# Fused cross-attention block on one core: LayerNorm gains moved behind the transposes, layer 1 kept with channels on partitions

## The chip, the cores and the metric

The kernel runs on one core of one Trainium2 chip. The metric is the device time of one execution in microseconds (us); lower is better.

The engines are called PE (TensorE: matmuls, PEld its weight loads), DVE (VectorE), ACT (ScalarE), POOL (GpSimd) and SP (SyncE, which here only issues DMAs). Each engine works through its own instructions in order; a semaphore wait holds everything behind it on that engine.

## What is computed

32 sequences go through two layers. Widths: D = 256 channels, S = 256 tokens, 77 context tokens, 16 heads of 16.

```python
# layer 0
qkv = x @ w_attn + b_attn
self = softmax(causal(q k^T / 4)) v ; cross = softmax(q ck^T / 4 + mask) cv   # ck, cv from the context
a = 0.5 * (self @ w_oproj + b_oproj + cross @ w_oproj + b_oproj)
n = ln(x + a) * ln1_g + ln1_b
m = gelu(n @ w_fc + b_fc) @ w_mproj + b_mproj
h = ln(n + m) * ln2_g + ln2_b
# layer 1: Q = h, K = V = context
attn = softmax(h @ ctx^T / 16)
X = h + attn @ ctx
out = relu(X @ W1.T + b1) @ W2.T + b2 + X
```

## The kernel before

One loop body holds four sequences at different stages; the code calls them c (oldest), a, b and q. For a the body computes row scores and their maxima, then softmax numerators and the products with v; for b it projects q and k and splits them into three bf16 parts; for q it projects k early; for c it runs the "tail": output projection, first norm, MLP, second norm and the whole of layer 1. The body is written out by hand as one list of steps for each engine (`body` under each engine's block), so that order is the schedule. Two bodies make one pass of a hardware loop of 14 passes; the first four and the last three bodies are written out.

Between the projection of b and its scores one body later lies a round trip through DRAM, because the bf16 parts have to be laid out on other partitions (`stack`). Its steps, in this order:

- DVE rounds `qk_f` to the high part (L951, `qk_hi`); this stands in DVE's list behind all 18 row maxima of a.
- POOL subtracts (L1062, `qk_r`, signal `qk_rest`).
- DVE rounds the rest (L954, `qk_mid`).
- POOL subtracts again (L1069, `qk_low`). Ahead of it in POOL's list stands the tail's `nb = n1 + b_m` (L1066).
- SP issues one DMA of `qk_p` to `parts_scratch` and, when it has landed, ten DMAs into `stack`. PE's next body begins with `row_scores(0)` (L443), which waits for them (`stack_in`).

Behind the first five score banks PE does `output_projection` (L527 with `wo`), into a PSUM bank, `gc[1]`, that DVE empties when it writes the previous sequence's `o_sb` (L1009).

The tail keeps tokens on partitions for both norms, for `x2` (the X above) and for the output. Since matmuls contract over partitions, `n1`, `h1` and `x2` are each transposed on PE (four 128x128 transposes, L520) and copied out by ACT (`nT`, `hT`, `x2T`; L750, L755). A norm is: DVE statistics, POOL's `rstd` by a power, meanwhile on DVE `layer_scale` (subtract the mean, times gamma; L918), then `layer_out` (times rstd, plus beta; L925). In layer 1, ACT writes the numerators `p2` and their sums `den2`, PE transposes `p2` (L601) right behind `products(1)` (L423) of a, ACT copies `p2T`, PE multiplies with the context (L608, `products2`), DVE divides by the sums and adds `h1` (L987), PE transposes `x2`, and `relu_in` (L576) and `relu_out` (L527 with `w2s`) follow.

## Time and profile before

| | |
|---|---|
| median of 3 runs | 1742.85 us (1740.36 to 1749.65) |
| profiled execution, its time | 1751.06 us |
| its span | 1749.3 us |
| mean granted TensorE clock | 0.956 of full speed |
| PE busy | 1574.7 us (90%) |
| DVE busy | 1004.0 us (57%) |
| ACT busy | 712.9 us (41%) |
| POOL busy | 503.4 us (29%) |

Busy time counts the stretches in which an engine executes at least one instruction. The span divided over 32 sequences is about 54.7 us each, which includes the bodies before the first tail and after the last scores.

### The profile page before, as it was taken

The numbers are of one execution on the slowest core, as the hardware profiler recorded it, in microseconds if no ns is written. First come the engines' busy times: TensorE is split into PE (matmuls) and PEld (weight loads), VectorE is DVE, ScalarE is ACT, GpSimd is POOL, SyncE is SP. The second block draws the span as 40 slices with busy tenths as digits, with TensorE's granted clock in tenths as the row PEclk, the third lists the DMA queues.
The fourth block names the chain that finished last, engine by engine and source line by source line (L and its number), as shares of the span: only waits on it lengthen the run. The fifth ranks groups of instructions, "written<-read, shape, count | busy, mean of one in ns | idle before, by whom it ended". The sixth has DMA issues, their size and how long they took to land.

```text
span 1749.3 us, 34403 instructions
## 1 busy us (share of the span) xinstructions
PE 1574.7 (90%) x11872; PEld 1196.4 (68%) x11904; DVE 1004.0 (57%) x2155; ACT 712.9 (41%) x1505; POOL 503.4 (29%) x620
## 2 busy tenths in 40 slices
PE   4579999999899998999999998999989899899886
PEld 2467767777677776767677776777767677777655
DVE  4356655666665565665566665556556456566541
ACT  0223445443344543344444434454334454334342
POOL 1222233232233322223323322332222332222320
PEclk7789999999999999999999999999999999999997
DMA  4835555334555543555543455554345554255500
GB/s 85 163 60 66 87 79 73 70 71 60 84 87 70 80 72 61 66 86 86 64 76 72 73 65 88 78 73 73 65 60 87 76 76 74 61 66 79 80 8 6
DMA packets 149677, 127.18 MB, mean 73 GB/s; under 512 B 12009, under 2 KB 124105, under 8 KB 149321
## 3 DMA queue, kind: packets, MB, share of 16 engines
q1 hardware_dynamic: 149576, 125.62, 46.8%
q8 instruction: 90, 1.47, 0.5%
q14 instruction: 11, 0.08, 0.0%
HBM read 87.14 MB, written 37.35 MB: 71 GB/s over the span
## 4 chain that ended last, share of the span: by engine, by line
issue 36%; PE 28%; DMA 16%; POOL 12%; SPq 4%; DVE 3%; ACT 2%; POOLq 0%; ACTq 0%; DVEq 0%
DMA stack<-parts_scratch 12%; PE gc_bank L555 7%; PE gc_bank L543 4%; POOL pf L1052 4%; PE ga_bank L543 4%; DMA parts_scratch<-qk_p 4%; PE ga_bank L508 3%; SPq L325 3%; PE gc_bank L527 2%; POOL qk_p L1069 2%; SPq L321 2%; PE score_bank L447 1%; POOL n L1082 1%; POOL xb L1087 1%; PE score_bank L463 1%
## 5 line engine op out<-in xcount | busy, mean ns | idle before, releaser
L891 DVE TENSOR_REDUCE mx<-score_bank 128x2 f32<-128x512 f32 (+3 forms) x576 | 350.5, 650 | 164.6 <-PE score_bank L447 86.0
L724 ACT ACTIVATE pf<-score_bank 128x512 f32<-128x512 f32 (+1 forms) x640 | 346.8, 596 | 89.0 <-PE score_bank L398 79.3
L555 PE MATMUL gc_bank<-wm,hid 128*128 128x256 f32 x1024 | 261.4, 388 | 0.0
L735 ACT ACTIVATE qk_f<-ga_bank,bqk 128x256 f32<-128x256 f32 (+1 forms) x192 | 71.2, 422 | 440.9 <-PE ga_bank L508 433.4
L849 DVE STREAM_TRANSPOSE tu<-o_bank 128x512 f32<-128x512 f32 x128 | 91.8, 717 | 211.4 <-PE o_bank L423 211.4
L1062 POOL TENSOR_TENSOR qk_r<-qk_f,qk_p 128x1178 f32<-128x1178 f32 x32 | 77.5, 2423 | 430.8 <-DVE qk_p L951 430.8
L555 PEld LDWEIGHTS gc_bank<-wm,hid 128*128 128x128 f32 x1024 | 182.2, 190 | 21.8
L423 PE MATMUL o_bank<-pf,vx 128*32 128x256 f32 (+2 forms) x3072 | 168.1, 349 | 4.2 <-issue 4.2
L443 PE MATMUL score_bank<-causal,identb 128*128 128x256 bf16 x256 | 79.9, 312 | 96.4 <-DMA stack<-parts_scratch 56.5
L1052 POOL TENSOR_SCALAR_AFFINE_SELECT pf<-pf 128x512 f32<-128x512 f32 x256 | 157.7, 641 | 0.0
L1059 POOL TENSOR_TENSOR rstd<-ve,half_pow 128x2 f32<-128x2 f32 x32 | 27.9, 872 | 408.2 <-DVE ve L913 408.2
L508 PE MATMUL ga_bank<-xTs,wqk 128*128 128x256 f32 x512 | 132.3, 393 | 9.9 <-DMA bqk<-in_b_qk 6.8
L543 PE MATMUL gc_bank<-nT,wfc 128*128 128x256 f32 x512 | 134.5, 397 | 0.7 <-ACT nT L750 0.7
L543 PE MATMUL ga_bank<-nT,wfc 128*128 128x256 f32 x512 | 130.9, 389 | 0.0
L423 PEld LDWEIGHTS o_bank<-pf,vx 128*32 128x32 f32 (+1 forms) x3072 | 82.5, 110 | 58.2 <-issue 36.0
L1043 POOL TENSOR_TENSOR ptick<-ptick 128x1 f32<-128x1 f32 x128 | 24.9, 195 | 322.4 <-ACT pf L724 322.3
L443 PEld LDWEIGHTS score_bank<-causal,identb 128*128 128x128 bf16 x256 | 28.8, 113 | 124.4 <-issue 100.2
L744 ACT ACTIVATE hid<-gc_bank,bfc 128x256 f32<-128x256 f32 x128 | 53.7, 471 | 146.7 <-PE gc_bank L543 146.5
L447 PE MATMUL score_bank<-stack 98*128 98x256 bf16 x512 | 113.3, 315 | 0.0
L508 PEld LDWEIGHTS ga_bank<-xTs,wqk 128*128 128x128 f32 x512 | 96.2, 198 | 22.8 <-DMA bqk<-in_b_qk 6.8
L398 PE MATMUL score_bank<-stack 102*128 102x256 bf16 x512 | 99.0, 275 | 4.6 <-DMA stack<-mT 4.3
L744 ACT ACTIVATE hid<-ga_bank,bfc 128x256 f32<-128x256 f32 x128 | 53.8, 471 | 120.8 <-PE ga_bank L543 120.8
(103 smaller groups left out, 2682.9 us busy)
## 6 DMA issues: line engine op xcount, KB each, us to landing
stack<-parts_scratch SPq DMA_DIRECT2D x192, 166.5 KB
parts_scratch<-qk_p SPq DMA_DIRECT2D x32, 883.5 KB, 4.2
stack<-parts_scratch SPq DMA_DIRECT2D x32, 384.0 KB
xTs<-in_x_chan SPq DMA_DIRECT2D x32, 256.0 KB, 2.6
stack<-parts_scratch SPq DMA_DIRECT2D x32, 256.0 KB
xt<-in_x_tok SPq DMA_DIRECT2D x32, 256.0 KB
out<-o_sb SPq DMA_DIRECT2D x32, 256.0 KB, 2.0
stack<-parts_scratch SPq DMA_DIRECT2D x32, 128.0 KB
```

Of the source, the lines that this page charges most:

```text
L398: mm = nc.tensor.matmul(t[:, e * S:(e + 1) * S], st[0:ROWS, h, COL_K:COL_K + P], st[0:ROWS, h, COL_Q:COL_Q + S], start=first, stop=last, s ...
L423: mm = nc.tensor.matmul(u[BLK * j:BLK * (j + 1), dst:dst + width], vx[s.par][0:rows, blk, QH * q + j, :], pf[q][0:rows, src + j * width:sr ...
L443: nc.tensor.matmul(o[:, :, P:S], identb[:, :], causal[:, 0:2, :], start=True, stop=False, skip_group_check=True)
L447: mm = nc.tensor.matmul(o[:, a, :], st[0:R, h, COL_Q + P:COL_Q + S], st[0:R, h, COL_K:COL_K + S], start=False, stop=a == 1, skip_group_che ...
L508: mm = nc.tensor.matmul(ga[:, g * width:(g + 1) * width], wqk[:, k, which, g, :], src[s.par][:, k, :], start=g == 0 and k == 0, stop=k == ...
L543: mm = nc.tensor.matmul(dst[:, e * S:(e + 1) * S], wfc[:, k, f * P:(f + 1) * P], nT[:, k, :], start=e == 0 and k == 0, stop=k == KC - 1, s ...
L555: mm = nc.tensor.matmul(gc[1][:, t * D:(t + 1) * D], hid[:, f, t * P:(t + 1) * P], wm[:, f, :], start=f == 0 and t == 0, stop=f == FC - 1, ...
L724: nc.scalar.activation(dst[0:rows, col:col + 512], score_bank(S_BANKS + m)[0:rows, :], ACT.Exp, scale=HD ** -0.5).then_inc(t_done, 1)
L744: nc.scalar.activation(hid[:, f, :], (gc[0], ga)[j % 2][:, e * S:(e + 1) * S], ACT.Gelu_apprx_tanh, bias=bfc[:, f:f + 1]).then_inc(gelu_do ...
L849: v.transpose(tu[q // 2][:, q % 2, :, :].rearrange("p b r -> p (b r)"), ob[q % 2][:, :]).then_inc(tu_ready, 1)
L891: v.tensor_reduce(dst, src, AX_X, ALU.max, negate=True).then_inc(s_done, 1)
L1052: g.affine_select(out=d, in_=d, compare_op=ALU.is_ge, fill=0.0, base=0, pattern=[[0, QH], [1, P]], channel_multiplier=-1).then_inc(causal_ ...
```

## The change

- **Norms.** `layer_scale` is gone. `layer_out` waits for the mean and for `rstd` and does (y - mean) * rstd in one tensor_scalar for each 128 tokens. Gamma and beta come in later, when ACT empties the transposes: there channels lie on partitions, so they are a scale and a bias for each partition (`affine_from_gc0`, two instructions of 128x256 in place of one of 128x512).
- **The residual `nb`.** It needs gamma and beta by token too, so POOL now makes it in two steps, n1 * gamma and + (b_m + beta), with a wait between them (`nscaled`). b_m + beta is made once, ahead of the loop.
- **Layer 1.** DVE divides `p2` by its sums (new, 128x154) ahead of its transposes, which wait for that (`p2_scaled`). `products2` and `relu_out` swap the roles of their operands, so that the results have channels on partitions; counts and shapes of their matmuls stay. `x2T` is then one DVE addition (128x512, PSUM and SBUF); the four transposes of `x2` and ACT's copy of them are gone.
- **Output.** b2 is a bias for each partition: DVE writes `o_sb` with two instructions of 128x256 in place of one of 128x512; POOL's `x2b` is gone, and so is the small memset that told SP. The output array is turned on the host. `gc[1]` has four uses for each sequence and not five, so its counters go by 4.
- **Loads.** Three parameters that were broadcast over the partitions are now loaded as two columns each, and two (gamma and beta of the first norm) as both: 15 loads for 13, with fewer bytes.

```diff
@@ -353,7 +352,7 @@
                 if c:
-                    sp.wait_ge(o_ready, c.n + 1)
+                    sp.wait_ge(gc1_evac, 4 * c.n + 4)
                     sp.dma_start(out[c.n], o_sb[:, :, :]).then_inc(out_done[c.par], 16)
@@ -571,7 +570,7 @@
                 if f == 0:
-                    pe.wait_ge(gc1_evac, 5 * s.n + 4)
+                    pe.wait_ge(x2_ready, s.n + 1)
                 for k in range(KC):
@@ -595,7 +594,7 @@
             def numerator2_transposes(s):
-                pe.wait_ge(p2_ready, 2 * s.n + 2)
+                pe.wait_ge(p2_scaled, s.n + 1)
                 into_gc1(s, 2)
@@ -603,24 +602,21 @@
 
-                pe.wait_ge(gc1_evac, 5 * s.n + 3)
-                for t in range(TB):
-                    mm = nc.tensor.matmul(gc[0][:, t * D:(t + 1) * D], p2T[:, t * P:(t + 1) * P], ct[s.par][:, :],
-                                          start=t == 0, stop=True, skip_group_check=True)
+                pe.wait_ge(gc1_evac, 4 * s.n + 3)
+                for k in range(KC):
+                    mm = nc.tensor.matmul(gc[0][:, k * S:(k + 1) * S], ct[s.par][:, k * P:(k + 1) * P], p2T[:, :],
+                                          start=k == 0, stop=True, skip_group_check=True)
                 mm.then_inc(gc0_ready, 1)
 
-            def x2_transposes(s):
-                pe.wait_ge(x2_ready, 2 * s.n + 2)
-                into_gc1(s, 3)
-                transposes(x2, gc[1]).then_inc(gc1_ready, 1)
-
-            def relu_out(s, t):
-
-                if t == 0:
+            def relu_out(s, m):
+
+                if m == 0:
                     pe.wait_ge(relu_half, 2 * s.n + 2)
-                    into_gc1(s, 4)
-                mm = by_token(gc[1], r2T, w2s, t)
-                if t == TB - 1:
+                    into_gc1(s, 3)
+                for k in range(KC):
+                    mm = nc.tensor.matmul(gc[1][:, m * S:(m + 1) * S], w2s[:, k, m * P:(m + 1) * P], r2T[:, k, :],
+                                          start=m == 0 and k == 0, stop=k == KC - 1, skip_group_check=True)
+                if m == KC - 1:
                     mm.then_inc(gc1_ready, 1)
@@ -692,7 +688,6 @@
                 do(b, values, 2)
-                do(c, x2_transposes)
                 do(a, numerators, 3, (4,))
@@ -749,9 +744,17 @@
 
+            def affine_from_gc0(s, use, dst, gamma, beta):
+
+                act.wait_ge(gc0_ready, 5 * s.n + use)
+                for k in range(KC):
+                    ins = nc.scalar.activation(dst[:, k, :], gc[0][:, k * S:(k + 1) * S], ACT.Identity,
+                                               scale=gamma[:, k:k + 1], bias=beta[:, k:k + 1])
+                ins.then_inc(gc0_evac, 1)
+
             def from_gc1(s, use, dst, src):
 
-                act.wait_ge(gc1_ready, 5 * s.n + use)
+                act.wait_ge(gc1_ready, 4 * s.n + use)
                 nc.scalar.activation(dst, src, ACT.Copy).then_inc(gc1_evac, 1)
@@ -763,7 +766,7 @@
                 if c:
-                    from_gc0(c, 1, flat(nT), gc[0][:, :])
+                    affine_from_gc0(c, 1, nT, g1c, be1c)
                     gelu(c, 0)
@@ -782,13 +785,14 @@
                 if c:
-                    from_gc0(c, 2, flat(hT), gc[0][:, :])
+                    wait(act, x2_ready, c.n)
+                    affine_from_gc0(c, 2, hT, g2c, be2c)
                 if a:
                     exps(a, 1, (4,))
                     exps(a, 2, (0, 1))
                 if c:
                     act.wait_ge(nm_ready, c.n + 1)
-                    wait(act, gc1_ready, 5 * (c.n - 1) + 3)
+                    wait(act, gc1_ready, 4 * (c.n - 1) + 3)
                     wait(act, rden2_ready, c.n)
@@ -800,8 +804,6 @@
                     exps(a, 3, (0, 1, 2, 3))
-                if c:
-                    from_gc1(c, 4, flat(x2T), gc[1][:, :])
                 if a:
@@ -912,35 +914,31 @@
 
-            def layer_scale(s, src, gamma, ln):
-
-                for t in range(TB):
-                    v.scalar_tensor_tensor(scaled[:, t, :], src[:, t, :], mv[:, t, 0:1], gamma[:, :],
-                                           ALU.subtract, ALU.mult).then_inc(scaled_ready, 1)
-
-            def layer_out(s, dst, beta, ln, done):
-                dve.wait_ge(scaled_ready, 4 * s.n + 2 * ln + 2)
+            def layer_out(s, dst, src, ln, done):
+
+                dve.wait_ge(mv_ready, 4 * s.n + 2 * ln + 2)
                 dve.wait_ge(rstd_ready, 2 * s.n + ln + 1)
                 for t in range(TB):
-                    v.scalar_tensor_tensor(dst[:, t, :], scaled[:, t, :], rstd[:, t:t + 1], beta[:, :],
-                                           ALU.mult, ALU.add).then_inc(done, 1)
+                    v.tensor_scalar(dst[:, t, :], src[:, t, :], mv[:, t, 0:1], rstd[:, t:t + 1],
+                                    ALU.subtract, ALU.mult).then_inc(done, 1)
 
             def both(t):
                 return t[:, :, :].rearrange("p t d -> p (t d)")
 
+            def flat(t):
+                return t[:, :, :].rearrange("p k s -> p (k s)")
+
             def body(i, at):
                 c, a, b, q = seqs(i, at)
                 if a:
                     row_max(a, range(2, 5))
                 if c:
-                    dve.wait_ge(gc1_ready, 5 * c.n + 1)
+                    dve.wait_ge(gc1_ready, 4 * c.n + 1)
                     dve.wait_ge(xb_ready, c.n + 1)
                     v.tensor_tensor(both(y), gc[1][:, :], both(xb), ALU.add).then_inc(gc1_evac, 1)
-                    dve.wait_ge(gc1_evac, 5 * c.n + 1)
+                    dve.wait_ge(gc1_evac, 4 * c.n + 1)
                     layer_stats(c, y, 0)
-                    dve.wait_ge(mv_ready, 4 * c.n + 2)
-                    layer_scale(c, y, g1s, 0)
-                    layer_out(c, n1, be1s, 0, n_ready)
+                    layer_out(c, n1, y, 0, n_ready)
                 if a:
@@ -953,14 +951,12 @@
                 if c:
-                    dve.wait_ge(gc1_ready, 5 * c.n + 2)
+                    dve.wait_ge(gc1_ready, 4 * c.n + 2)
                     dve.wait_ge(nb_ready, c.n + 1)
                     v.tensor_tensor(both(z), gc[1][:, :], both(nb), ALU.add).then_inc(gc1_evac, 1)
-                    dve.wait_ge(gc1_evac, 5 * c.n + 2)
+                    dve.wait_ge(gc1_evac, 4 * c.n + 2)
                     layer_stats(c, z, 1)
-                    dve.wait_ge(mv_ready, 4 * c.n + 4)
-                    layer_scale(c, z, g2s, 1)
-                    layer_out(c, h1, be2s, 1, h_ready)
+                    layer_out(c, h1, z, 1, h_ready)
                 if b:
@@ -976,16 +972,19 @@
                     turned(a, 1)
-                    reciprocals(a, 0)
-                    normalized(a, 0)
                 if c:
                     dve.wait_ge(p2_ready, 2 * c.n + 2)
                     v.reciprocal(rden2[:, :], den2[:, :]).then_inc(rden2_ready, 1)
                     dve.wait_ge(rden2_ready, c.n + 1)
+                    r = rden2[:, :]
+                    rb = bass.AP(r.tensor, r.offset, [[TB, P], [1, TB], [0, SE]])
+                    v.tensor_tensor(p2[:, :, :], p2[:, :, :], rb, ALU.mult).then_inc(p2_scaled, 1)
+                if a:
+                    reciprocals(a, 0)
+                    normalized(a, 0)
+                if c:
                     dve.wait_ge(gc0_ready, 5 * c.n + 4)
-                    for t in range(TB):
-                        v.scalar_tensor_tensor(x2[:, t, :], gc[0][:, t * D:(t + 1) * D], rden2[:, t:t + 1], h1[:, t, :],
-                                               ALU.mult, ALU.add).then_inc(x2_ready, 1)
+                    v.tensor_tensor(flat(x2T), gc[0][:, :], flat(hT), ALU.add).then_inc(x2_ready, 1)
                 if a:
@@ -1003,12 +1002,12 @@
                 if c:
-                    dve.wait_ge(gc1_ready, 5 * c.n + 5)
-                    dve.wait_ge(x2b_ready, c.n + 1)
+                    dve.wait_ge(gc1_ready, 4 * c.n + 4)
                     wait(dve, out_done[1 - c.par], 16 * (c.half + c.par))
-                    v.tensor_tensor(both(o_sb), gc[1][:, :], both(x2b), ALU.add).then_inc(gc1_evac, 1)
-                    dve.wait_ge(gc1_evac, 5 * c.n + 5)
-                    v.memset(tick[:, 3:4], 0.0).then_inc(o_ready, 1)
+                    for m in range(KC):
+                        ins = v.scalar_tensor_tensor(o_sb[:, m, :], gc[1][:, m * S:(m + 1) * S], b2c[:, m:m + 1], x2T[:, m, :],
+                                                     ALU.add, ALU.add)
+                    ins.then_inc(gc1_evac, 1)
 
@@ -1037,6 +1036,7 @@
                 g.tensor_scalar(wo[:, :, :], wo[:, :, :], 0.5, None, ALU.mult).then_inc(wo_ready, 1)
+                g.tensor_tensor(bms[:, :], bms[:, :], be1s[:, :], ALU.add).then_inc(bm_ready, 1)
 
@@ -1062,8 +1062,11 @@
                     pool.wait_ge(n_ready, 2 * c.n + 2)
-                    wait(pool, gc1_evac, 5 * (c.n - 1) + 2)
-                    g.tensor_tensor(nb[:, :, :], n1[:, :, :], twice(bms), ALU.add).then_inc(nb_ready, 1)
+                    wait(pool, gc1_evac, 4 * (c.n - 1) + 2)
+                    pool.wait_ge(bm_ready, 1)
+                    g.tensor_tensor(nb[:, :, :], n1[:, :, :], twice(g1s), ALU.mult).then_inc(nscaled, 1)
+                    pool.wait_ge(nscaled, c.n + 1)
+                    g.tensor_tensor(nb[:, :, :], nb[:, :, :], twice(bms), ALU.add).then_inc(nb_ready, 1)
                 if b:
@@ -1076,20 +1079,16 @@
                     clear_masked(a, 3)
-                if c:
-                    pool.wait_ge(x2_ready, 2 * c.n + 2)
-                    wait(pool, gc1_evac, 5 * c.n)
-                    g.tensor_tensor(x2b[:, :, :], x2[:, :, :], twice(b2s), ALU.add).then_inc(x2b_ready, 1)
                 if a:
 
                     pool.wait_ge(tok_in[a.par], 48 * (a.half + 1))
-                    wait(pool, gc1_evac, 5 * (a.n - 1) + 1)
+                    wait(pool, gc1_evac, 4 * (a.n - 1) + 1)
                     g.tensor_tensor(xb[:, :, :], xt[a.par][:, :, :], twice(bos), ALU.add).then_inc(xb_ready, 1)
 
             run(pool, body, {0: before_xb, 1: before_tail})
 
 
-N_LOADS = 13
+N_LOADS = 15
 N_CONST_DMA = 2 * 2 + 1
```

POOL's list around `qk_low`, first body with a tail, before:

```order
L1059 TENSOR_TENSOR rstd<-ve,half_pow 128x2 [waits ve_ready]
L1062 TENSOR_TENSOR qk_r<-qk_f,qk_p 128x1178 [waits qk_hi]
L1066 TENSOR_TENSOR nb<-n,bms 128x512 [waits n_ready]
L1069 TENSOR_TENSOR qk_p<-qk_r,qk_p 128x1178 [waits qk_mid]
L1043 TENSOR_TENSOR ptick<-ptick 128x1 [waits t_done]
L1052 AFFINE_SELECT pf<-pf 128x4x128
L1052 AFFINE_SELECT pf<-pf 128x512
```

and after the change:

```order
L1059 TENSOR_TENSOR rstd<-ve,half_pow 128x2 [waits ve_ready]
L1062 TENSOR_TENSOR qk_r<-qk_f,qk_p 128x1178 [waits qk_hi]
L1067 TENSOR_TENSOR nb<-n,g1s 128x512 [waits bm_ready,n_ready]
L1069 TENSOR_TENSOR nb<-nb,bms 128x512 [waits nscaled]
L1072 TENSOR_TENSOR qk_p<-qk_r,qk_p 128x1178 [waits qk_mid]
L1043 TENSOR_TENSOR ptick<-ptick 128x1 [waits t_done]
L1052 AFFINE_SELECT pf<-pf 128x4x128
L1052 AFFINE_SELECT pf<-pf 128x512
```

Between `qk_r` and the second subtraction into `qk_p` there are two instructions where there was one, the second of them behind a wait.

DVE's list from `turned(1)` (`tu` from a PSUM bank) on, before (`x` is x2, `den` den2):

```order
L849 STREAM_TRANSPOSE tu<-o_bank 128x512 [waits pv_ready]
L854 RECIPROCAL rden<-tu 128x32 [waits tu_ready]
L862 TENSOR_TENSOR tu<-tu,rden 128x32x16 [waits rden_ready]
L983 RECIPROCAL rden<-den 128x2 [waits p2_ready]
L987 SCALAR_TENSOR_TENSOR x<-gc_bank,rden,h 128x256 [waits gc0_ready,rden2_ready]
L987 SCALAR_TENSOR_TENSOR x<-gc_bank,rden,h 128x256
L867 TENSOR_TENSOR att<-tu 128x2x8x16 [waits onorm_ready]
L993 TENSOR_TENSOR vx<-ga_bank,bvs 77x16x16 [waits v_ready]
```

and after (`p` is p2):

```order
L851 STREAM_TRANSPOSE tu<-o_bank 128x512 [waits pv_ready]
L977 RECIPROCAL rden<-den 128x2 [waits p2_ready]
L981 TENSOR_TENSOR p<-p,rden 128x154 [waits rden2_ready]
L856 RECIPROCAL rden<-tu 128x32 [waits tu_ready]
L864 TENSOR_TENSOR tu<-tu,rden 128x32x16 [waits rden_ready]
L987 TENSOR_TENSOR x2T<-gc_bank,hT 128x512 [waits gc0_ready]
L869 TENSOR_TENSOR att<-tu 128x2x8x16 [waits onorm_ready]
L992 TENSOR_TENSOR vx<-ga_bank,bvs 77x16x16 [waits v_ready]
```

The reciprocal of the sums moved up behind `turned(1)`, followed by the new scaling of `p2`.

PE's list from `products(1)` (o_bank) to `products2` (`ct`), before:

```order
L423 MATMUL o_bank<-pf,vx 32x256 [waits tu_ready,t_done,causal_done]
L423 MATMUL o_bank<-pf,vx 32x256 x3
L423 MATMUL o_bank<-pf,vx 32x128 x4
L423 MATMUL o_bank<-pf,vx 32x256 x4
L601 MATMUL gc_bank<-ident,p 77x128 [waits gc1_evac,p2_ready]
L601 MATMUL gc_bank<-ident,p 77x128
L406 MATMUL score_bank<-stack 77x256 [waits t_done]
L406 MATMUL score_bank<-stack 77x256
L398 MATMUL score_bank<-stack 128x256 [waits t_done]
L398 MATMUL score_bank<-stack 128x256
L608 MATMUL gc_bank<-ct,p2T 128x256 [waits gc1_evac]
```

and after:

```order
L422 MATMUL o_bank<-pf,vx 32x256 [waits tu_ready,t_done,causal_done]
L422 MATMUL o_bank<-pf,vx 32x256 x3
L422 MATMUL o_bank<-pf,vx 32x128 x4
L422 MATMUL o_bank<-pf,vx 32x256 x4
L600 MATMUL gc_bank<-ident,p 77x128 [waits gc1_evac,p2_scaled]
L600 MATMUL gc_bank<-ident,p 77x128
L405 MATMUL score_bank<-stack 77x256 [waits t_done]
L405 MATMUL score_bank<-stack 77x256
L397 MATMUL score_bank<-stack 128x256 [waits t_done]
L397 MATMUL score_bank<-stack 128x256
L607 MATMUL gc_bank<-p2T,ct 128x256 [waits gc1_evac]
```

PE's transposes of `p2` stand at the same place and wait for DVE's scaling, no longer for ACT's exponentials.

## Rows read from the trace of the kernel before

**Rows 1.** The page, part 1: busy time, share of the span, instructions.

```profile
PE 1574.7 (90%) x11872; PEld 1196.4 (68%) x11904; DVE 1004.0 (57%) x2155; ACT 712.9 (41%) x1505; POOL 503.4 (29%) x620
```

**Rows 2.** Waits of PE from 150 to 1690 us: total, times, longest.

```profile
PE score_bank L443 <- issue: 34.9, 8, 4.9
PE score_bank L443 <- DMA stack<-parts_scratch: 28.5, 17, 2.4
...
PE score_bank L443 <- DVE mx L891: 2.4, 5, 0.5
```

**Rows 3.** The chain that ended last, 850 to 960 us: start, length, what.

```profile
848.85 4.23 DMA parts_scratch<-qk_p
...
858.32 14.46 DMA stack<-parts_scratch
872.78 2.96 issue
```

**Rows 4.** Timeline, 944 to 953 us: start, length, engine, instruction [idle before, releaser].

```profile
944.26 0.77 DVE L951 CAST qk_p<-qk_f 128x1178 bf16<-128x1178 f32 x1
...
945.11 2.42 POOL L1062 TENSOR_TENSOR qk_r<-qk_f,qk_p 128x1178 f32<-128x1178 f32 x1 [12.39 <-DVE qk_p L951]
...
947.48 1.28 POOL L1066 TENSOR_TENSOR nb<-n,bms 128x512 f32<-128x512 f32 x1
947.56 1.83 DVE L954 CAST qk_p<-qk_r 128x1178 bf16<-128x1178 f32 x1 [2.54 <-POOL qk_r L1062]
...
949.47 2.27 POOL L1069 TENSOR_TENSOR qk_p<-qk_r,qk_p 128x1178 bf16<-128x1178 f32 x1 [0.71 <-DVE qk_p L954]
...
951.88 0.39 SPq L352 DMA_DIRECT2D parts_scratch<-qk_p  x1
```

**Rows 5.** DVE's two roundings by line: shortest, median, longest in ns.

```profile
L951 DVE CAST qk_p<-qk_f x32: 764/768/775, 23.2 to 1616.3; 128x1178 bf16<-128x1178 f32 x32
L954 DVE CAST qk_p<-qk_r x32: 775/1824/1830, 26.6 to 1619.6; 128x1178 bf16<-128x1178 f32 x32
```

**Rows 6.** Timeline, 900 to 956 us, start of a body: columns as in rows 4.

```profile
927.03 0.67 DVE L1009 TENSOR_TENSOR o_sb<-gc_bank,n 128x512 f32<-128x512 f32 x1
...
927.76 1.99 PE L527 MATMUL gc_bank<-wo,attT 128*128 128x256 f32 x8
```

**Rows 7.** Timeline, 900 to 956 us, around the transposes of `p2`.

```profile
913.26 1.29 PE L423 MATMUL o_bank<-pf,vx 128*32 128x256 f32 x24
...
914.48 0.44 PE L601 MATMUL gc_bank<-ident,p 128*77 128x128 f32 x2
914.62 0.72 DVE L849 STREAM_TRANSPOSE tu<-o_bank 128x512 f32<-128x512 f32 x1 [1.40 <-PE o_bank L423]
...
914.84 1.23 POOL L1052 TENSOR_SCALAR_AFFINE_SELECT pf<-pf 128x512 f32<-128x512 f32 x2
```

**Rows 8.** Groups by line: form, count | busy us, mean ns of one | idle before.

```profile
L987 DVE SCALAR_TENSOR_TENSOR x<-gc_bank,rden,h 128x256 f32<-128x256 f32 x64 | 28.0, 480 | 6.8 <-PE gc_bank L608 3.2
...
L867 DVE TENSOR_TENSOR att<-tu 128x256 f32<-128x256 f32 x64 | 26.9, 420 | 1.1
...
L520 PE MATMUL gc_bank<-ident,x 128*128 128x128 f32 x128 | 19.8, 278 | 1.5 <-DVE x L987 1.5
...
L983 DVE RECIPROCAL rden<-den 128x2 f32<-128x2 f32 x32 | 4.9, 152 | 0.8 <-ACT p L794 0.8
```

**Rows 9.** Waits of PE's weight loads, whole span: total, times, longest.

```profile
PEld gc_bank L520 <- DVE n L925: 12.0, 22, 4.4
```

**Rows 10.** Timeline, 931 to 945 us: ACT's biased copies and the first norm's end.

```profile
931.52 0.84 ACT L735 ACTIVATE qk_f<-ga_bank,bqk 128x256 f32<-128x256 f32 x2 [8.76 <-PE ga_bank L508]
...
932.82 0.88 DVE L925 SCALAR_TENSOR_TENSOR n<-scaled,rstd,be1s 128x256 f32<-128x256 f32 x2 [0.27 <-POOL rstd L1059]
...
934.44 0.60 ACT L750 ACTIVATE nT<-gc_bank 128x512 f32<-128x512 f32 x1 [0.34 <-PE gc_bank L520]
...
935.40 1.08 PE L543 MATMUL gc_bank<-nT,wfc 128*128 128x256 f32 x4
```

More of the change, by code:

```diff
@@ L155, in build @@
         rstd = sb("rstd", [P, TB])
-        scaled = sb("scaled", [P, TB, D])
         n1 = sb("n1", [P, TB, D])
@@ L169, in build @@
         p2T = sb("p2T", [SE, S])
-        x2 = sb("x2", [P, TB, D])
         x2T = sb("x2T", [P, KC, S])
-        x2b = n1
         r2T = sb("r2T", [P, KC, S])
-        o_sb = sb("o_sb", [P, TB, D])
+        o_sb = sb("o_sb", [P, KC, S])
         scb = [bank(f"score_bank{n}") for n in range(SC_BANKS)]
@@ L335, in body @@
                 if a:
-                    wait(sp, gc1_ready, 5 * (a.n - 1))
+                    wait(sp, gc1_ready, 4 * (a.n - 1))
                     wait(sp, xb_ready, a.n - 1)
@@ L513, in into_gc1 @@
             def into_gc1(s, use):
-                wait(pe, gc1_evac, 5 * s.n + use)
+                wait(pe, gc1_evac, 4 * s.n + use)
             def transposes(src, dst):
@@ L1144 @@
         "be1": L0_xattn_ln1_b,
-        "g2": L0_xattn_ln2_g,
-        "be2": L0_xattn_ln2_b,
+        "g1_col": columns(L0_xattn_ln1_g),
+        "be1_col": columns(L0_xattn_ln1_b),
+        "g2_col": columns(L0_xattn_ln2_g),
+        "be2_col": columns(L0_xattn_ln2_b),
         "w1T": chunks(np.asarray(L1_xattn_W1).T),
@@ L1149 @@
         "w2T": chunks(np.asarray(L1_xattn_W2).T),
-        "b2": L1_xattn_b2,
+        "b2_col": columns(L1_xattn_b2),
     }
```

26 lines of the change are left out of this document (14 added, 12 removed).

## The prediction, as it stood before the changed kernel ran

> **What bounds the kernel now.** I read the page's busy times first. PE is busy 90% of the span [rows 1], so the first guess is that PE sets the time and that four transposes less for each sequence are a gain. The waits of PE say otherwise. Between 150 and 1690 us PE waited 30 times, once for each body, ahead of the body's first score bank (L443) [rows 2]: 17 times for the DMA into `stack`, 1.7 us each, 8 times for something the view calls "issue", 4.4 us each, and only 5 times for DVE, half a microsecond. The view's other lines are a fraction of that. So PE has been idle when a body starts in nearly every one of them: it finished the old body earlier than it could begin the new one.
>
> The chain of waits shows what it waited for [rows 3]: the write of `qk_p` to DRAM, 4.23 us, then the issues and the reads into `stack`, the last of which lands 14.46 us after the last issue. In this body another 2.96 us follow in which PE has its data and does not start; these are the "issue" cases, 8 of the 13 jumps back of the hardware loop, and they too are counted from the landing, 872.78 us. In a plain body PE starts as soon as the data have landed. The cycle that sets the period is therefore: landing, first score banks, `output_projection`, the other scores (with the tail's matmuls between them), the last maximum, DVE `qk_hi`, POOL, DVE, POOL `qk_low`, DMA, landing. What lies between `qk_low` and the landing on PE, so the whole of layer 1, has 1.7 us to spare in a plain body.
>
> The timeline shows the links from `qk_hi` to the DMA [rows 4]: DVE 944.26, POOL `qk_r` 945.11 to 947.53, POOL `nb` 947.48 to 948.76, DVE `qk_mid` 947.56 to 949.39, POOL `qk_low` 949.47 to 951.74, DMA issued at 951.88. There is no slack in it but 0.71 us of POOL between `nb` and `qk_low`. The rounding that yields `qk_mid` takes 1.82 us in the median, while the other rounding of the same shape takes 0.77, and its own shortest case 0.775 [rows 5]. The long one runs exactly while POOL makes `nb`, and it ends 0.63 us after `nb` does. I read this as DVE being held up by POOL's instruction until that one ends.
>
> The Trainium skill says the same (SBUF — State Buffer, the section with the diagram of the ports): the pair of ports that DVE and GpSimd share is taken for a whole instruction and the other blocks fully. By that rule a second `nb` instruction delays `qk_mid` or is delayed by it, never beside it; the rows agree for the first one.
>
> **The change, part by part.**
>
> *Second instruction for `nb` (POOL).* It is a 128x512 addition like today's, 1.28 us [rows 4], ahead of `qk_low` in POOL's list. The multiplication takes the place of today's `nb`, to 948.76. Then either DVE's rounding gets in first (948.76 to 949.39, as today) and the addition follows, to about 950.66: `qk_low` starts 1.19 us later than 949.47. Or the addition goes first, to about 950.1 with a semaphore hop, and the rounding ends at 950.75: 1.35 us later. If DVE and POOL did not hold each other up, `qk_low` would start at 950.1, 0.65 later. I take 1.3. All of it is on the cycle; queued behind are `qk_low`, SP's write and its ten DMAs, PE's next body. `nb` itself is needed only 5 us later.
>
> *Output in two instructions (DVE).* `o_sb` runs at 927.03 for 0.67 us and `output_projection` starts at 927.76, right behind it, since it needs the bank [rows 6]. The new form (PSUM, a scalar for each partition, SBUF, 128x256) is that of L987: 28.0 us over 32 pairs, 0.88 a pair [rows 8]. Against 0.67 that is +0.2 us for `output_projection`, on the cycle; bounds 0.1 (PE had barely finished its own scores) and 0.25.
>
> *Norms.* `layer_scale` ran while POOL made `rstd`, so its removal alone gives nothing. `layer_out` comes 0.27 us after `rstd` and takes 0.88 us for two [rows 10]. The trace has no tensor_scalar of 128x256; it lies between 0.88 (no faster) and about 0.4 (the unhindered rounding's 0.77 us for 1178 columns, scaled to 512, plus overhead). `n1` is thus up to 0.45 us earlier. PE's weight loads waited for `n1` 22 times, 12.0 us in all of which 4.4 in one [rows 9], so at most 0.35 us a body comes back. Against it stands ACT: two copies of 128x256 take 0.84 us, one of 128x512 takes 0.60, +0.24; `nT` would be ready at 935.3 and `up` started at 935.40 [rows 10], so it is only just covered, and eats part of an earlier start. I take a gain of 0.15, between 0 and 0.35. `h1` and `hT` lie behind `qk_low` and count only for PE's spare time.
>
> *p2 scaled ahead of its transposes.* PE's `products(1)` starts at 913.26 and the transposes at 914.48 without a gap. DVE's `turned(1)` must wait for those products, 914.62 to 915.34 [rows 7]; behind it now come the reciprocal (0.15) and the scaling (128x154, under the 0.42 of 128x256 [rows 8], I take 0.3). That ends at 915.9 if POOL leaves DVE alone, and at 916.3 if DVE is held until POOL's selects on `pf` are done at 916.07 [rows 7]. So PE, in order, stands still 1.5 to 1.9 us in each body, with the next scores, `products2` and all of layer 1 behind it. This is a new wait on the busiest engine.
>
> *x2.* Gone: four transposes, 19.8 us over 32, 0.6 us of PE [rows 8], and ACT's copy, 0.60 us like that of `nT` [rows 10], of which nothing waited on PE, as `products(2)` lay between. `relu_in` does not wait for `x2T`: the addition is done before values, scores and `products(2)` are. POOL's `x2b` (1.28 us) was off every chain. `products2` and `relu_out` keep their counts and shapes: nothing.
>
> PE's tail thus becomes 0.9 to 1.3 us longer. It ends before the landing in a plain body with 1.7 us to spare, and the landing itself moves by 1.3: no cost. In the 5 bodies where PE or DVE decided, the tail's +0.9 to +1.3 takes the place of the landing's +1.3, which is nearly the same sum. DMA traffic, SP's order and the loads at the start cost nothing: the weights are issued a whole body ahead of the first tail.
>
> **Sum.** For each body 1.3 + 0.2 - 0.15 = 1.35 us, over 30 bodies that have both a tail and a next projection: 40 us. The last two sequences run without cover, as a chain of latencies; there the pair of x2 (0.88), transposes (0.6) and copy (0.6) give way to reciprocal moved, scaling 0.3, one addition of some 0.7, and 0.24 twice at ACT: about 1 us saved. Total +39 us. The profiled execution would be 1749.3 + 39 = 1788 us of span. It stood 8 us above the median of the runs (1751.06 for 1742.85), so the median becomes 1742.85 + 39 = **1782 us**. With the bounds of each term, (0.65 or 1.19 to 1.35) + (0.1 to 0.25) - (0.35 to 0), the blocked case spans 0.95 to 1.6 a body, 1770 to 1790, and the unblocked one 0.4 to 0.9, 1754 to 1769.
>
> **The rivals.**
>
> - *PE is the bound after all (faster).* If bodies started when PE gets free, 0.6 us a body less would count, and `n1`'s 0.15: 30 x 0.75 = 22 us, 1720, provided the wait for p2's scaling were hidden. It would need zero idle time at L443, and that was under 0.6 us in 5 of 30 bodies only. It decides once the landing comes before PE is done. A weaker form, in which `nb`'s second step costs nothing and the rest cancels, gives 1743.
> - *PE's new wait decides (slower).* If PE's tail grew by more than the 1.7 us spare plus the landing's 1.3, so by over 3 us, PE would set the start. 1.9 us of waiting less 0.6 does not reach it; the granted clock could fall to half behind such a wait, and another 1.7 us of slower work would bring the growth to 3.0, at the edge. With 0.7 us a body on top: 1803.
> - *The jump back of the loop.* 8 of 13 cost some 3 us behind the landing [rows 3]. If a shorter PE list makes them all cheap, 24 us come back: 1758; if all 13 are dear, 15 us more: 1797. PE's list shrinks by only some 20 instructions of about 1500 in a pass.
>
> The Trainium skill (Runtime: NRT & Kernel Launch, Instruction fetch mechanics) says that a taken branch whose target is not in the window of fetched pages has to fetch it by DMA before going on. By it the pause stays while the loop starts at the same place in a page; no row shows the place.
>
> **Chances.** The forecast (blocked, 1770 to 1790) 0.62; unblocked on the same cycle, 1754 to 1769, 0.10; PE's new wait or dearer jumps, above 1790, 0.12; cheaper jumps, near 1758, 0.05; gains and losses cancel, near 1743, 0.05; faster 0.06. A range from 1756 to 1798 leaves out no more than 2 in 10. The measurement tells about 0.5% from no change, 9 us: faster 0.06, same 0.06, slower 0.88.
>
> **What would show it.** In the trace of the changed kernel: two `nb` groups of 1.27 us each on POOL; the stretch from `qk_hi`'s end to `qk_low`'s end 8.0 us long (945.03 to 951.74 before, 6.7); PE's waits at L443 again for the DMA, about as long; a new PE wait of 1.5 to 1.9 us for DVE `p`; the o_sb pair at 0.88 us; x2's transposes gone. I am wrong if L443's waits shrink to nothing, if `qk_low` starts no later behind `qk_hi`, or if the issue pauses change in number.

## The result, and the profile after

The changed kernel is slower, by less than was predicted: 1757.4 us median over 21 runs (1751.46 to 1771.46) against 1745.72 for the kernel before (21 runs), ratio 1.007, 95% interval 1.005 to 1.0091. Two later sessions gave 1.0087 (1.0054 to 1.012) and 1.0194 (1.0158 to 1.023). The forecast was +39 us; the first comparison shows +12. The profiled execution has a span of 1770.7 us against 1749.3, +21, but it was slower (1772.46 us) than any of the 21 runs, so it shows where time goes and not how much in the median.

PE's waits in the kernel after, 150 to 1710 us (total, times, longest), stand against [rows 2]:

```profile
PE gc_bank L600 <- DVE p L981: 42.7, 30, 1.8
PE score_bank L442 <- DMA stack<-parts_scratch: 21.9, 13, 2.2
PE gc_bank L526 <- DVE o_sb L1008: 8.9, 28, 0.4
PE score_bank L442 <- DVE mx L893: 8.4, 17, 0.6
```

The wait for p2's scaling is there, 1.4 us a body; so is that of `output_projection` for `o_sb`, 0.3 us. In 13 of the 30 bodies PE waits for the landing. In the other 17 it goes from the old body into the new one without a wait: the data had landed, and PE itself was late. The 17 waits for DVE (`mx`) do not start a body. They stand about 1.6 us into it, ahead of the fourth score bank, as here:

```profile
985.68 0.28 PE L442 MATMUL score_bank<-causal,identb 128*128 128x256 bf16 x1
...
987.21 0.28 PE L442 MATMUL score_bank<-causal,identb 128*128 128x256 bf16 x1 [0.35 <-DVE mx L893]
```

In the kernel before PE was late in 5 of 30 bodies, those with the DVE wait of [rows 2]; in four of them an "issue" pause at the products (L423, 4.2 us in all) had held it up in the old body. The line that is missing is the one that led [rows 2]: no wait at the first score bank is named "issue", where there were 8 with 34.9 us.

The instruction queue went with them. The page before and the page after say (packets, MB, share):

```profile
q8 instruction: 90, 1.47, 0.5%
q8 instruction: 18, 0.29, 0.1%
```

In the trace after, these 18 all lie before 250 us or after 1613 us. From the second pass of the loop on nothing is fetched, and no jump costs anything. In the trace before, the other 72 packets lie in the eight passes that begin with a pause, nine in each; PE started those passes 2.6 to 3.1 us behind the landing, 23 us in all. Mostly it was every second jump; why the others were spared no run shows.

The stretch that [rows 4] show, in a body of the kernel after, on POOL:

```profile
953.87 2.42 POOL L1062 TENSOR_TENSOR qk_r<-qk_f,qk_p 128x1178 f32<-128x1178 f32 x1 [12.61 <-DVE qk_p L949]
956.25 1.27 POOL L1067 TENSOR_TENSOR nb<-n,g1s 128x512 f32<-128x512 f32 x1
957.59 1.68 POOL L1069 TENSOR_TENSOR nb<-nb,bms 128x512 f32<-128x512 f32 x1
959.23 2.27 POOL L1072 TENSOR_TENSOR qk_p<-qk_r,qk_p 128x1178 bf16<-128x1178 f32 x1
```

and on DVE:

```profile
953.02 0.77 DVE L949 CAST qk_p<-qk_f 128x1178 bf16<-128x1178 f32 x1
956.32 1.83 DVE L952 CAST qk_p<-qk_r 128x1178 bf16<-128x1178 f32 x1 [2.53 <-POOL qk_r L1062]
```

From `qk_hi`'s end (953.79) to the end of `qk_low` (961.50) it is 7.7 us, against 6.7 before: the second step costs 1.0 (the median of all bodies says the same). The rounding slipped in between the two `nb` instructions; the second then lasted 1.68 us in place of 1.27, in which it first waited for DVE. So each of the two engines was held up by the other's instruction here: DVE 1.83 us for a rounding that takes 0.77, and POOL 1.68 for 1.27.

PE's tail comes in two speeds. A quick one (body at 623 us):

```profile
659.88 0.44 PE L600 MATMUL gc_bank<-ident,p 128*77 128x128 f32 x2 [1.24 <-DVE p L981]
660.16 0.39 PE L405 MATMUL score_bank<-stack 102*77 102x256 bf16 x2
...
660.80 1.13 PE L607 MATMUL gc_bank<-p2T,ct 77*128 77x256 f32 x4
...
667.98 1.99 PE L617 MATMUL gc_bank<-r2T,w2s 128*128 128x256 f32 x8
```

and a slow one (body at 1040 us):

```profile
1077.59 0.71 PE L600 MATMUL gc_bank<-ident,p 128*77 128x128 f32 x2 [1.74 <-DVE p L981]
1078.10 0.63 PE L405 MATMUL score_bank<-stack 102*77 102x256 bf16 x2
...
1078.95 1.91 PE L607 MATMUL gc_bank<-p2T,ct 77*128 77x256 f32 x4
...
1088.65 1.99 PE L617 MATMUL gc_bank<-r2T,w2s 128*128 128x256 f32 x8
```

The same instructions take 0.63 in place of 0.39 us and 1.91 in place of 1.13 right behind the wait, and the last group starts 11.06 us behind the first in place of 8.10. The windows view has the mean granted clock of the two stretches, as a share of full speed, in its third-last column:

```profile
659.00:671.70 12.70, 10.06 (x88) 6.84 (x88) 6.93 (x15) 4.49 (x10) 3.91 (x6) 1.00 1.03 89
1077.00:1090.00 13.00, 12.41 (x86) 8.54 (x87) 5.15 (x11) 4.45 (x9) 2.97 (x5) 0.74 0.94 78
```

Full speed is 2.4 GHz, its other level 1.2; the second stretch began at the lower one. Time at the lower level is called half clock below. Such a body is 53.4 us long (1040.2 to 1093.6), a quick one 51.4 (623.0 to 674.4). Eight of the 28 bodies between 156 and 1617 us took 52.9 to 53.7 us, and in all of them PE had finished the old body only after the data had landed, or within 0.1 us of it.

Half clock fell into 18 of the 30 tails. PE then reached the end of the old body some 1.7 us later in 13 of them and some 3.0 us later in 5. All 17 bodies that PE began late are among the 18. They began up to 1.8 us behind the landing, where a body that waits for it begins 0.13 us behind; beyond that the 17 lost 10.7 us in sum. The same count over the changed kernel's profiles in the two later sessions gives 1.6 us (8 late bodies) and 21.3 us (20).

The wait for the scaling is 1.24 to 1.32 us in some bodies and 1.73 to 1.81 in others; half clock followed on either kind in some bodies and not in others. In a body with the longer one DVE's scaling stands behind POOL's selects:

```profile
972.46 1.22 POOL L1052 TENSOR_SCALAR_AFFINE_SELECT pf<-pf 128x512 f32<-128x512 f32 x2
972.88 0.12 DVE L977 RECIPROCAL rden<-den 128x2 f32<-128x2 f32 x1
973.04 0.82 DVE L981 TENSOR_TENSOR p<-p,rden 128x154 f32<-128x154 f32 x1
...
973.91 0.45 PE L600 MATMUL gc_bank<-ident,p 128*77 128x128 f32 x2 [1.74 <-DVE p L981]
```

It took 0.82 us and ended just behind the selects (973.68).

### The profile page after: what moved, and what is told of

Its sections match the earlier page's. It is cut to its first block, busy times and chain, and to the rows that moved or that the text cites. A ratio compares the mean times of both kernels' runs of the same rounds, so it can differ in the third digit from the quotient of the medians.

```text
span 1770.7 us, 33892 instructions
## 1 busy us (share of the span) xinstructions
PE 1583.2 (89%) x11744; PEld 1194.0 (67%) x11776; DVE 946.0 (53%) x2027; ACT 726.5 (41%) x1537; POOL 508.6 (29%) x621
## 4 chain that ended last, share of the span: by engine, by line
PE 47%; issue 24%; DMA 10%; POOL 7%; DVE 6%; SPq 3%; ACT 3%; DVEq 0%; POOLq 0%; ACTq 0%
PE gc_bank L554 9%; DMA stack<-parts_scratch 8%; PE gc_bank L542 5%; PE ga_bank L507 5%; PE ga_bank L542 5%; PE o_bank L422 4%; PE gc_bank L526 3%; DMA parts_scratch<-qk_p 2%; POOL pf L1052 2%; SPq L324 2%; PE score_bank L397 2%; PE gc_bank L575 2%; PE ga_bank L487 2%; PE score_bank L462 1%; PE score_bank L405 1%
## 5 line engine op out<-in xcount | busy, mean ns | idle before, releaser
L1059 POOL TENSOR_TENSOR rstd<-ve,half_pow 128x2 f32<-128x2 f32 x32 | 22.6, 705 | 404.4 <-DVE ve L915 404.4
L442 PE MATMUL score_bank<-causal,identb 128*128 128x256 bf16 x256 | 72.1, 282 | 62.2 <-DMA stack<-parts_scratch 49.4
L397 PE MATMUL score_bank<-stack 102*128 102x256 bf16 x512 | 104.2, 287 | 4.6 <-DMA stack<-mT 4.3
L542 PEld LDWEIGHTS gc_bank<-nT,wfc 128*128 128x128 f32 x512 | 91.3, 193 | 21.2 <-ACT nT L751 12.2
L405 PE MATMUL score_bank<-stack 102*77 102x256 bf16 x512 | 102.3, 293 | 0.4
```

Source lines behind the costliest of these rows:

```text
L397: mm = nc.tensor.matmul(t[:, e * S:(e + 1) * S], st[0:ROWS, h, COL_K:COL_K + P], st[0:ROWS, h, COL_Q:COL_Q + S], start=first, stop=last, s ...
L405: mm = nc.tensor.matmul(t[0:SE, e * S:(e + 1) * S], st[0:ROWS, h, COL_C:COLS], st[0:ROWS, h, COL_Q:COL_Q + S], start=first, stop=last, ski ...
L542: mm = nc.tensor.matmul(dst[:, e * S:(e + 1) * S], wfc[:, k, f * P:(f + 1) * P], nT[:, k, :], start=e == 0 and k == 0, stop=k == KC - 1, s ...
```

## The experiments

The ratios are to the kernel before, on the same chip in the same session; the code cuts are shortened. There were three sessions, each on another chip: (1) both padded kernels, p2 scaled early, one `nb` instruction; (2) the changed kernel, late `nb` in it and in the kernel before, both moves at once; (3) the shortened kernel before, all three moves, p2 scaled early again, the changed kernel again. The changed kernel does not stand in session 1, and it had 1.007 in the first comparison (a session of its own), 1.0087 in session 2 and 1.0194 in session 3. A time from session 1 can be set against it only within that spread.

**Where did the jumps' pauses go?** Three kernels. The first lengthens PE's code inside the loop:

```diff
+def pads(count):
+    for _ in range(count):
+        nc.tensor.matmul(gc[1][:, 511:512], identb[:, :], identb[:, 0:1], start=True, stop=True, ...)
 def numerator2_transposes(s):
-    pe.wait_ge(p2_scaled, s.n + 1)
     into_gc1(s, 2)
+    pads(6)            # only in the loop's bodies
+    pe.wait_ge(p2_scaled, s.n + 1)
```

> The changed kernel with six one-column matmuls (with their weight loads, 12 PE instructions) in each body inside the hardware loop, placed where PE waits for p2's scaling. A pass of the loop then has 1648 PE instructions, as before the change (1645), against 1624. Theory A (the change made the pass short enough that PE's code is not fetched again, which took away 8 pauses of 3 us behind the landing): pauses of about 3 us named issue come back in 6 to 13 of the 13 jumps, the instruction queue has 60 packets or more instead of 18, time 20 to 35 us above the changed kernel's 1757, so 1777 to 1792, ratio 1.018 to 1.027. Rival B (the pauses went because PE now reaches the jump later, relative to the DMA): no pauses, 18 packets, time within 4 us of 1757.

Measured: 1780.46 us, ratio 1.0265 (1.0212 to 1.0318). Its page has 63 instruction packets, and its waits between 150 and 1710 us have the old line again:

```profile
PE gc_bank L607 <- DVE p L988: 30.8, 30, 1.3
PE score_bank L442 <- DMA stack<-parts_scratch: 24.7, 19, 2.3
PE score_bank L442 <- issue: 23.1, 5, 5.3
```

Five pauses and not six or more, but the packets (18 and nine for each of five passes) and the line are as theory A has them. The time is in its range, and above the changed kernel's in each session, by 0.7 to 1.9%; how much of that the padding costs is open, since the changed kernel did not run beside it. The profiled execution was the quickest of its six: its span of 1767.3 us is below that of the changed kernel's first profile. The 24 instructions run inside the wait for p2, which got shorter (30.8 for 38.2 to 42.7 us).

The second has the same instructions once, ahead of the loop:

```diff
-    pads(6)            # only in the loop's bodies
+    pads(12)           # only in the first body with a tail
```

> The changed kernel with twelve one-column matmuls (24 PE instructions) once, in the first body with a tail, ahead of the hardware loop; the loop keeps its 1624 instructions but starts 24 instructions later in PE's code. Theory A in the form that the length of a pass decides: nothing comes back, within 3 us of 1757, 18 packets. Theory A in the form that the place decides (a pass that reaches into one more page of code is fetched again): pauses and packets as with the padding in the loop, 1777 to 1792. Rival B: nothing.

Measured: 1779.78 us, ratio 1.0233 (1.0192 to 1.0274); 45 packets, 3 pauses of 8.8 us in all. So the place of the loop counts too, not length alone. That is neither of theory A's two forms as written: three pauses are fewer than the padding in the loop brought. Only 9 us of its time lie in the pauses. The clock was at half for 106 us between 150 and 1600 us, against 78, 48 and 92 in the changed kernel's three profiles; whether the rest of the time comes from the padding or from the session is not shown.

The third is the kernel before, with code taken out where PE has time to spare:

```diff
 def transposes(src, dst):
     for k in range(KC):
         for t in range(TB):
+            if src is not n1 and (k, t) != (KC - 1, TB - 1):
+                continue
```

> The kernel before with three of the four transposes of h1 and of x2 left out in each body: 12 PE instructions less a body, 24 a pass of the loop (1621 in place of 1645), with nothing else of the change. Those transposes lie behind qk_low, where PE has time to spare. Theory A (PE's pass became short enough that its code is not fetched again): about 18 instruction packets in place of 90, no waits named issue at the first score bank, 20 to 27 us less than the kernel before, ratio 0.985 to 0.989. Rival B (the pauses belong to the old schedule, not to the length of PE's code): pauses and packets stay, ratio 1.00, since the transposes were covered.

Measured: 1716.82 us, ratio 0.989 (0.985 to 0.9929), 18 packets, and at the first score bank:

```profile
PE score_bank L443 <- DMA stack<-parts_scratch: 53.5, 29, 2.5
```

No wait for "issue" is left, and every body waits for the landing. That is 1.1%, some 19 us (16 by the medians), from 24 PE instructions less in a pass, nothing else of the change present, and at the edge of theory A's range. The transposes left out explain little of it: in the kernel before PE was late in only 5 bodies, four of them by a pause, and those 5 lost 0.4 us behind the landing and 2.4 us in the DVE waits; half clock was much the same, 65 us between 150 and 1600 us against 68. Theory A holds; rival B is out. Two things stay open. The tail that is written out ahead of the loop lost 12 instructions too, so this run does not part length from place. And which jumps pause is not a matter of code alone: the kernel before with late `nb`, below, has the code length of the kernel before and 6 pauses for its 8.

**Is PE's tail or the DMA cycle the limit?** Two kernels that each shorten one of the two in the changed one. Scaling p2 ahead of `turned(1)` (in words):

```diff
-    turned(a, 1)
-    [reciprocal of den2, scaling of p2]
+    [reciprocal of den2, scaling of p2]
+    turned(a, 1)
```

> The changed kernel with the reciprocal and the scaling of p2 moved ahead of turned(1) on DVE. Theory C (PE's wait for p2, 1.2 to 1.7 us a body, and the half clock that follows it in some ten bodies make PE the one that starts a body late): the wait falls to about 0.4 us, no half clock in the tail, bodies of 53.4 us become 51.3 to 51.9 us, 15 to 25 us less, so 1732 to 1742, ratio 0.992 to 0.998. Rival D (only the cycle through nb and the DMA sets the time, PE's tail is hidden): within 4 us of 1757, ratio 1.005 to 1.009.

Measured: 1772.48 us, ratio 1.0205 (1.0159 to 1.0251), although its profile shows what was asked for: the wait for p2 is 6.5 us in all, and all 30 bodies start with the landing, 78.7 us of waiting. That is above the range of either theory. The repeat:

> Repeat of the kernel with only the scaling of p2 moved up, which had 1.0205 where the changed kernel had 1.0087. If the half clock behind the longer wait for the landing (2.6 us a body, ahead of the scores, on the cycle) is what it costs, it is again above the changed kernel, 1.012 to 1.025, with bodies of 52.5 to 53.7 us wherever the first scores run at half clock and 51.2 where not. If the first result was chance, it is 1.003 to 1.009.

It gave 1.0121 (1.0092 to 1.015), at the lower edge of the first of the two ranges, and below the changed kernel in its session, whose expectation was:

> The changed kernel once more, beside p2_first on the same chip: 1.005 to 1.010.

and which had 1.0194 (1.0158 to 1.023), outside of what was expected. In session 2 the changed kernel was measured, beside the moves of `nb` that follow, as

> The changed kernel itself, as the measure for the three beside it on the same chip. In the profiles the tail's half-clock stretches come and go between kernels that differ little; the theory that the granted clock behind PE's wait for p2 decides much of the time expects 1.005 to 1.02, with a body of 53.4 us wherever the clock is half in the tail and 51.3 to 51.9 where it is not; the theory that only the DMA cycle decides expects 1.007 as before.

with 1.0087 (1.0054 to 1.012). Only session 3 had the two kernels side by side, and there the early scaling was 13 us faster (1754.82 for 1767.9 us), just under theory C's 15 to 25. Its own 1.0205 in session 1 has no partner. So a gain of under 1% is seen in one session and not confirmed by another. The profile says why there was little to gain: with PE's tail cut below the landing, PE waits for the landing instead, 2.6 us a body. In 17 bodies of the first profile half clock came behind that wait, over the first scores, which lie on the cycle: 0.42 and 0.64 us in place of 0.27 and 0.38 for the same matmuls.

```profile
1292.95 0.42 PE L442 MATMUL score_bank<-causal,identb 128*128 128x256 bf16 x1
1293.16 0.64 PE L446 MATMUL score_bank<-stack 98*128 98x256 bf16 x2
```

One instruction for `nb` (a kernel that leaves out the addition of the bias, for the time alone):

```diff
-    g.tensor_tensor(nb, n1, twice(g1s), ALU.mult).then_inc(nscaled, 1)
-    pool.wait_ge(nscaled, c.n + 1)
-    g.tensor_tensor(nb, nb, twice(bms), ALU.add).then_inc(nb_ready, 1)
+    g.tensor_tensor(nb, n1, twice(g1s), ALU.mult).then_inc(nb_ready, 1)
```

> The changed kernel with one instruction for nb on POOL: the addition of b_m + beta is left out. Rival D: qk_low starts 1.0 us earlier in all 30 bodies and all of it counts, 30 us less, 1727. Theory C: it counts only in the bodies that start with the landing (about 14 of 30), 10 to 17 us less, 1740 to 1747, ratio 0.997 to 1.001; in the others the wait of PE or DVE at the first score bank stays and the period is unchanged.

Measured: 1768.62 us, ratio 1.0147 (1.0097 to 1.0196), inside the changed kernel's spread of 1.007 to 1.0194 and above what either theory gave. `qk_low` does start 1.0 us earlier in every body, and PE begins 28 bodies late, without a wait for the landing:

```profile
PE gc_bank L600 <- DVE p L981: 45.7, 30, 1.8
PE score_bank L442 <- DVE mx L893: 15.0, 28, 0.6
...
PE score_bank L442 <- DMA stack<-parts_scratch: 2.1, 2, 1.3
```

Half clock was granted for 110 us between 150 and 1600 us, the most of all these kernels. The 28 late bodies began 47.5 us in sum later than the landing allowed (10.7 us in 17 bodies of the changed kernel's first profile). So the microsecond saved on the cycle went into waiting for PE: the cycle alone is no longer the limit. Whether the time itself fell in its session is not known.

**Both at once.** First, both `nb` instructions behind `qk_low` on POOL (in words):

```diff
     qk_r
-    nb * gamma ; nb + bias
     qk_low
+    nb * gamma ; nb + bias
```

> The changed kernel with both nb instructions behind the second subtraction (qk_low) in POOL's list. DVE's rounding then takes 0.77 us in place of 1.83 and qk_low starts about 2.0 us earlier behind qk_hi. Cycle theory: the landing comes 2.0 us earlier in every body, up to 60 us less. Theory C (PE's wait for p2 and the half clock behind it set the start as soon as the landing is early): the gain is swallowed, as in the run with one nb instruction, where the landing came 1.0 us earlier and 28 of 30 bodies started with PE or DVE; within 15 us of the changed kernel beside it.

Measured: 1732.5 us, ratio 0.9965 (0.9941 to 0.9988). `qk_low` ends 2.0 us earlier behind `qk_hi`; almost no wait for the landing is left (0.5 us), PE begins 28 bodies late, and the gain against the changed kernel beside it (1751.95) stops at 20 us of the 60. Theory C had allowed 15. The same move in the kernel before:

> The kernel before with its one nb instruction behind qk_low. The rounding takes 0.77 us, qk_low starts 1.0 us earlier behind qk_hi. Its PE has no wait for p2. Cycle theory and theory C agree here: about 1.0 us less a body until PE sets the start (it had 1.7 us to spare), so 25 to 35 us less, ratio 0.980 to 0.986. If the landing is not what sets the start, the ratio is 1.00.

Measured: 1725.89 us, ratio 0.992 (0.9888 to 0.9952): 13 us, half of what was expected. `qk_low` ends 1.0 us earlier, as expected. Its PE waits name the rest, "issue" 18.8 us in 6 pauses at L443 and 10.2 us in 7 at the products (L423): the jumps and the fetches remain. PE also began 8 bodies late, 14 us in sum behind what the landing allowed. Then both moves in the changed kernel, `nb` late and p2 scaled early:

> The changed kernel with nb behind qk_low and with reciprocal and scaling of p2 ahead of turned(1). Landing 2.0 us earlier and PE's tail about 1.1 us shorter, no pauses at the jumps, no wait in the tail behind which the clock falls. Theory C: both limits move together, bodies of 49.5 to 50 us, 1695 to 1715, ratio 0.973 to 0.984. If the scaling's place is of no account, it ends where nb_late ends.

Measured: **1687.79 us, ratio 0.9708** (0.9671 to 0.9746), a little below theory C's range. The rounding is no longer held up (DVE and POOL, timeline of this kernel):

```profile
963.04 0.77 DVE L952 CAST qk_p<-qk_r 128x1178 bf16<-128x1178 f32 x1 [2.54 <-POOL qk_r L1062]
963.90 2.27 POOL L1065 TENSOR_TENSOR qk_p<-qk_r,qk_p 128x1178 bf16<-128x1178 f32 x1 [0.89 <-DVE qk_p L952]
```

and the two limits nearly coincide; waits of PE:

```profile
PE score_bank L442 <- DMA stack<-parts_scratch: 18.4, 27, 1.5
PE gc_bank L526 <- DVE o_sb L1008: 11.5, 31, 1.8
PE gc_bank L600 <- DVE p L979: 8.4, 30, 1.9
```

A body takes 49.4 us. p2's scaling costs a wait only in name: 8.4 us over 30 bodies. `nb` late alone gave 20 us, the early scaling alone 13 in the one session that can tell; together they give 64 against the changed kernel's 1752 in that session. Half clock is part of it: 3.4 us between 150 and 1600 us, where either move alone had 72 in its first profile. How the gain divides between the shorter cycle and the clock no run shows.

Last, `o_sb` ahead of the first two row maxima as well (in words):

```diff
-    row_max(b, (0, 1))
     [o_sb]
+    row_max(b, (0, 1))
```

> The kernel with nb behind qk_low and p2 scaled early (0.971 before), and in addition o_sb ahead of the first two row maxima in DVE's list. output_projection no longer waits for o_sb (0.3 to 0.4 us a body), but where a body starts with less than 0.9 us of DVE's time to spare the first two maxima come later and PE waits for them at the fourth score bank. If the first decides: 8 to 10 us less, ratio 0.965 to 0.967. If the second: equal or up to 10 us more, 0.971 to 0.977.

Measured: 1680.5 us, ratio 0.9699 (0.9671 to 0.9728), between the two expectations, and not to be told from the 0.9708 of session 2. The wait for `o_sb` is gone but for one of 1.8 us, and PE waits 23.5 us for the maxima in its place.

## Why the prediction was wrong

- **The cycle through the landing sets the time: right for the kernel before, not for the changed one.** In the kernel before PE waited at the start of 25 bodies, 17 times for the landing. Leaving six transposes out of PE's spare time gained no more than the 23 us that the jumps had cost. One reading was wrong without harm to the sum: the 5 waits for DVE do not stand at a body's start, they stand 1.6 us into it; in those bodies PE was late. In the changed kernel PE was late in 17 of 30.
- **Second `nb` instruction: right, mis-sized.** Term 1.3 us a body, measured 1.0 (7.7 for 6.7 us). The order was the first of the two that the text gave (1.19), but behind DVE's end (958.15) the addition needed only another 1.12 us, not 1.28.
- **`o_sb`: right.** The pair takes 0.86 us (0.88 predicted). PE's new wait for it is 0.3 us (8.9 us over 28), but at full clock `output_projection` begins 2.5 us behind the start of a body that waits for the landing in the kernel before and 2.7 us in the changed one: the predicted 0.2.
- **Norms' gain of 0.15: not there.** The tensor_scalar took 0.41 us, 0.74 a pair, against 0.88; ACT's copies with scale and bias took 1.02 us a pair and not 0.84 (32.6 us over 32), and PE's `up` waits 0.2 us for `nT` in half the bodies. `qk_hi` starts 16.5 us behind `output_projection` in both kernels.
- **The jumps stay as they are: this step failed.** The sum held the eight pauses unchanged, and the text put the cheap jumps at 0.05 because "PE's list shrinks by only some 20 instructions of about 1500 in a pass". 21 of 1645 were enough: no pause is left of eight, which had held PE 23 us behind the landing. The price of 24 us in the rival was right; its chance was not, and a change in the number of pauses was one of the prediction's own signs of being wrong. The kernel before, shortened by 24 instructions in a pass, shows the effect by itself, -19 us; the changed kernel, lengthened by 24, has five pauses and 45 packets more. That the rival's 1758 meets the measured 1757.4, and that 39 - 24 = 15 is near the measured 12, is partly luck: the terms of the cycle as measured, 1.0 + 0.2 - 0 a body, give 36 - 23 = 13 us, and what PE's late starts (next point) and half clock in either kernel add is not in that.
- **PE's tail is covered, at no cost: this failed too, in 17 of 30 bodies.** The growth by itself stayed under the spare time, as written: from the transposes of p2 to the end of a quick tail it is 10.1 us after and 10.5 before, and with the wait of 1.24 to 1.81 us (1.5 to 1.9 predicted) the tail is 0.8 to 1.3 us longer. But 18 tails had half clock behind the wait, and with it came another 1.7 us or 3.0; in 17 of them the landing came first. The prediction had this as a rival and put the slower work at 1.7 us, the size of the milder kind. Counted as late starts it cost 10.7 us in the first profile, 1.6 and 21.3 us in the other two. Half clock between 150 and 1600 us was 78, 48 and 92 us in them; the kernel before had 68 in its profile, mostly behind the waits for the landing and the pauses.
- **The end: no gain seen.** From the 31st `output_projection` on, 98.9 us before and 103.4 after, where 1 us less was expected. Half clock differs there, 28 us before and 41 after. The kernel padded in the loop has the same end as the changed one and needed 99.2 us with 31 us of half clock. So the chain is about as long as before, and most of the 4.5 us goes with the clock.

The Trainium skill (Runtime: NRT & Kernel Launch, Instruction fetch mechanics) gives PE's instruction memory as 128 KiB, filled in blocks of 16 KiB, and says that a jump out of the fetched window stalls. The traces agree with the blocks (1.47 MB in 90 packets is 16 KB each) and with the stall (8 of 13 jumps, 2.6 to 3.1 us behind the landing). Both kernels' passes, 1645 and 1624 instructions, are below the 2048 that the page gives, and the longer one was fetched again all the same: fitting by count is not enough. What rule decides it no run here shows.

## What to carry to other kernels

Ask of a loop whose engines wait "issue" behind its jump how long the busiest engine's code is and whether a few instructions less would end the fetching; look at the instruction queue's packets first. Count as part of PE's time what half clock behind a new wait can add, and not the wait alone. Where two limits stand within a microsecond or two of each other, moving one shows little: move both, and only then judge either. Work that POOL does for later use belongs behind, and not ahead of, what the cycle waits for: one addition of 1.27 us ahead of `qk_low` cost the cycle 1.0 us here, since DVE's rounding was held up by it, and two cost 2.0.

## What the runs showed that was not expected

- 12 matmuls of one column ahead of a loop brought three pauses back through the place of the loop in PE's code (18 packets became 45). The time, 1.0233, is above the changed kernel's 1.007 to 1.0194 of other sessions, by an amount that the sessions leave open.
- A pass that begins with a pause has nine instruction packets, in every kernel that has pauses: 90, 72, 63 and 45 packets are 18 and nine times 8, 6, 5 and 3.
- A kernel without a 1.3 us instruction on the cycle stood at 1.0147, between the 1.007 and 1.0194 of the one with it, at 110 us of half clock against 48 to 92.
- The same changed kernel stood at 1.007, 1.0087 and 1.0194 in three sessions, each with an interval of 0.2 to 0.4% to either side. For a kernel whose waits bring the clock down in some bodies, an interval from one session is too narrow.
